# Layer 0 of a four-layer graph network: its opening work reordered over the engines

## The edit

The arithmetic stays the same but for the first two broadcasts of beta, which read `beta` itself in f32 in place of its two parts. The members' mask is made after the layer norm, and its transposes follow those of the normed rows. The first two row blocks of the adjacency are turned and copied out ahead of `agg`, the others later than before; blocks 2 and 4 to 7 all go through `ps_c`. `zc` of pairs 0 and 1 stands between the steps of the softmax over hyperedges. GpSimd forms beta's low part and `share`. All eight `degree` sums stand in the loop over pairs, one in every second pass from the seventh on.

```diff
@@ -78,7 +78,7 @@
     by_rows = lambda t: t.rearrange("p (j m n) -> p m j n", j=2, n=F)
-    turned_into = (ps_a, ps_b, ps_a, ps_d, ps_b, ps_c, ps_c, ps_c)
+    turned_into = (ps_a, ps_b, ps_c, ps_d, ps_c, ps_c, ps_c, ps_c)
     w_st, both_st = flat(w_hl[:, 0:2]), flat(w_hl[:, 1:3])
@@ -158,6 +158,16 @@
                 .then_inc(S["spread"], 1)
+            pool.wait_ge(S["spread"], 3)
+            for q, c in enumerate(halves):
+                pool.wait_ge(S["bhi"], q + 1)
+                nc.gpsimd.tensor_tensor(bhl[F:P, c], beta[F:P, c], bhl[F:P, c].bitcast(F32), ALU.subtract)\
+                    .then_inc(S["blo"], 1)
+            pool.wait_ge(S["beta"], 2)
+            pool.wait_ge(S["blo"], 2)
+            nc.gpsimd.tensor_scalar(share[:], share[:], sign[:, 0:1], 0.5, ALU.mult, ALU.add)\
+                .then_inc(S["shared"], 1)
+            pool.wait_ge(S["shared"], 1)
             for s in range(PAIRS):
@@ -201,6 +211,13 @@
 
+            def early_b_in(s):
+
+                for rows, c in zip(rows_of, halves):
+                    last = nc.tensor.matmul((ps_a, ps_b)[s][:, c], flat(sel[rows, s]).bitcast(F32), beta[rows, c],
+                                            start=True, stop=True)
+                last.then_inc(S["b_in"], 1)
+
             def keep_busy(to, times):
@@ -210,10 +227,6 @@
             keep_busy(ps_d[:, 0:P], 4)
-            after("hmask")
-            for k in range(NT):
-                last = nc.tensor.transpose(ps_d[0:E, k * P:(k + 1) * P], mask_rows[:, k, :], ident[:])
-            last.then_inc(S["hm_turned"], 1)
             after("spread")
@@ -223,8 +236,10 @@
                 last.then_inc(S["xt"], 1)
-            after("w_copied")
-            keep_busy(ps_b[:, 0:P], 4)
+            after("hmask")
+            for k in range(NT):
+                last = nc.tensor.transpose(ps_d[0:E, k * P:(k + 1) * P], mask_rows[:, k, :], ident[:])
+            last.then_inc(S["hm_turned"], 1)
             after("v_lo")
@@ -238,21 +253,20 @@
             product(ps_b, w_st, (xhh, xll)).then_inc(S["ht"], 1)
+            after("xw_out")
+            turn_rows(0, ("hn_out", 1))
             after("alex")
...
             last.then_inc(S["al_turned"], 1)
+            turn_rows(1, ("ht_out", 1))
             after("al_out")
-            after("hn_out")
             after("const", 8)
...
             last.then_inc(S["agg"], 1)
-            after("xw_out")
-            turn_rows(0, ("hn_out", 1))
             after("agg_d")
             nc.tensor.transpose(agg_turned, flat(agg_d[0:E]), ident[0:E, 0:E]).then_inc(S["agg_back"], 1)
-            turn_rows(1, ("ht_out", 1))
             after("late_in", 5 * 16)
@@ -260,24 +274,24 @@
             nc.tensor.matmul(se_ps, av_rep[:], u_t[:], start=True, stop=True).then_inc(S["se"], 1)
-            turn_rows(2, untied(0))
+            after("selectors", 2)
+            after("beta", 2)
+            after(*untied(0))
+            early_b_in(0)
+            after(*untied(1))
+            early_b_in(1)
+            turn_rows(2, ("tanh_b", 2))
             turn_rows(3, ("lc", 1))
-            turn_rows(4, untied(1))
+            turn_rows(4, untied(2))
             after("blo", 2)
-            after("selectors", 2)
-            after(*untied(2))
-            b_in(0)
-            turn_rows(5, ("tanh_b", 2))
+            after("zc_done")
+            b_in(2)
             after(*untied(3))
...
             last.then_inc(S["c_turned"], 1)
-            after(*untied(4))
-            b_in(1)
-            turn_rows(6, untied(5))
-            after("zc_done")
-            b_in(2)
+            turn_rows(5, untied(4))
 
@@ -294,11 +308,12 @@
                 if s == LAG:
-                    turn_rows(7, untied(6))
+                    turn_rows(6, untied(5))
                 if s + 1 < PAIRS:
...
                 if s == LAG + 1:
+                    turn_rows(7, untied(6))
                     after("split", 2)
@@ -383,7 +398,8 @@
             after("x_in", 16)
-            norm.on_vector(dve, x, hx, pair, mask_members)
+            norm.on_vector(dve, x, hx, pair)
+            mask_members()
             after("v_hi")
@@ -408,13 +424,13 @@
             after("agg_inv")
-            ts(agg_d[:], agg_ps.unsqueeze(1).broadcast_to([P, 2, F]), agg_inv[:, 0:1], None, ALU.mult)\
-                .then_inc(S["agg_d"], 1)
             after("late_in", 5 * 16)
...
             ts(age[:], age_raw[:], agg_inv[:, 0:1], 0.5, ALU.mult, ALU.mult).then_inc(S["age"], 1)
+            ts(agg_d[:], agg_ps.unsqueeze(1).broadcast_to([P, 2, F]), agg_inv[:, 0:1], None, ALU.mult)\
+                .then_inc(S["agg_d"], 1)
             after("he_ex")
@@ -433,13 +449,14 @@
             tt(lc[:], mask_rows[:], se_ps.unsqueeze(1).broadcast_to(wide), ALU.add).then_inc(S["lc"], 1)
+            after("ht_out")
+            after("agg2", 4)
+            zc_step(0)
             after("lc")
...
             tt(lc[:], lc[:], over_e(0), ALU.subtract).then_inc(S["lcs"], 1)
-            for q, c in enumerate(halves):
-                after("bhi", q + 1)
-                tt(bhl[F:P, c], beta[F:P, c], bhl[F:P, c].bitcast(F32), ALU.subtract).then_inc(S["blo"], 1)
+            zc_step(1)
             after("lce")
@@ -448,24 +465,18 @@
                lc_stat[:, 2, :].unsqueeze(2).unsqueeze(3).broadcast_to(twice), ALU.mult).then_inc(S["c_n"], 1)
-            after("ht_out")
-            after("agg2", 4)
-            zc_step(0)
-            after("beta", 2)
-            ts(share[:], share[:], sign[:, 0:1], 0.5, ALU.mult, ALU.add).then_inc(S["shared"], 1)
+            zc_step(2)
 
...
                 if q == 0:
-                    zc_step(1)
                     after("chi", 1)
...
                 tt(chl[F:P, c], ps_d[F:P, c], chl[F:P, c].bitcast(F32), ALU.subtract).then_inc(S["clo"], 1)
-            zc_step(2)
 
@@ -545,7 +556,6 @@
             fn(w_t[:], ps_b[0:F, 0:P], ACT.Copy).then_inc(S["w_copied"], 1)
-            fn(norm.early[:], eps[:], ACT.Exp)
             after("v_ready")
@@ -558,6 +568,7 @@
                 fn(al[:, c], ps_b[0:E, c], ACT.Prelu, alpha=0.2).then_inc(S["lean"], 1)
+            fn(norm.early[:], eps[:], ACT.Exp)
             after("peak")
@@ -566,8 +577,8 @@
             fn(h_t[:], ps_b[:], ACT.Copy).then_inc(S["ht_out"], 1)
-            for k in range(2):
-                degree(k)
+            untie(0)
+            untie(1)
             after("agg_back")
@@ -577,37 +588,34 @@
             fn(u_t[:], u_ps, ACT.Tanh, bias=fcb_col[:, 0:1]).then_inc(S["ut_out"], 1)
-            untie(0)
             for q, c in enumerate(halves):
...
                 fn(bhl[:, c], beta[:, c], ACT.Copy).then_inc(S["bhi"], 1)
-            untie(1)
+            untie(2)
+            after("agg2", 4)
+            relu_step(0)
+            exp_step(0)
             after("lcs")
             fn(lc[:], lc[:], ACT.Exp).then_inc(S["lce"], 1)
-            untie(2)
             untie(3)
+            relu_step(1)
+            exp_step(1)
             untie(4)
-            untie(5)
-            after("agg2", 4)
-            relu_step(0)
             after("c_turned")
...
             fn(chl[:, halves[1]], ps_d[:, halves[1]], ACT.Copy).then_inc(S["chi"], 1)
-            exp_step(0)
-            untie(6)
-            after("blo", 2)
-            for s in range(1, PAIRS + 1):
+            for s in range(2, PAIRS + 1):
                 if s < PAIRS:
                     relu_step(s)
-                if s == 1:
-                    exp_step(1)
                 if s == 2:
-                    untie(7)
-                if s >= 3:
+                    exp_step(2)
+                if 2 <= s <= 4:
+                    untie(s + 3)
+                if s >= 4:
                     exp_step(s - 1)
-                if s % 3 == 2 and 5 <= s <= 20:
-                    degree(s // 3 + 1)
+                if s % 2 == 1 and 7 <= s <= 21:
+                    degree((s - 7) // 2)
                 if s == LAG + 3 + APART * (NT - 1):
```

## The program it belongs to

```python
def _L0_gnn_ref(x, H, adj, nhid, W, W_ind, a_node, a_gn, a_ge, fcW, fcb, av):
    h = x @ W
    maskEN = H.T                                   # 64 hyperedges x 1024 nodes
    s = jax.nn.leaky_relu(h @ a_node, 0.2)
    logits = jnp.where(maskEN[None, :, :] > 0, s[:, None, :], NEG)
    alpha = jax.nn.softmax(logits, axis=-1)        # over nodes
    agg = jnp.einsum('ben,bnf->bef', alpha, h)
    beta = jax.nn.sigmoid((h @ a_gn)[:, None, :] + (agg @ a_ge)[:, :, None])
    all_he = beta[..., None] * h[:, None, :, :] + (1.0 - beta[..., None]) * agg[:, :, None, :]
    deg = jnp.maximum(adj.sum(-1), 1.0)[:, None]
    industry = jnp.einsum('nm,bmf->bnf', adj / deg, x @ W_ind)
    all_he = jax.nn.elu(all_he)
    he = jax.nn.elu(agg)
    se = attn_scores(he)                           # tanh(f @ fcW + fcb) @ av
    logits2 = jnp.where(H[None, :, :] > 0, se[:, None, :], NEG)
    coefs1 = jax.nn.softmax(logits2, axis=-1)      # over hyperedges
    g = jnp.einsum('bne,benf->bnf', coefs1, all_he)
    ...                                            # industry and g are mixed by a softmax of two
```

## Baseline

| what | value |
|---|---|
| time before, median of 3 runs | 416.23 us (416.0 to 417.12) |
| span of the profiled execution, slowest core | 415.6 us (cores: 411.4 to 415.6) |
| PE busy | 384.0 us (92%) |
| DVE busy | 312.5 us (75%) |
| ACT busy | 304.5 us (73%) |
| POOL busy | 164.1 us (39%) |
| POOL L163, the sums of the 32 pairs | 75.8 us, 2395 ns each |
| first and last start of L163 on that core | 33.71 us; the last two, back to back, from 112.55 us |

### Its profile

The page is one execution under the profiler, slowest core; times in us unless marked ns, Lnnn a source line. Parts: engine busy times, 40 slices in busy tenths (PEclk is TensorE's granted clock), DMA queues, the critical chain, the costliest instruction groups (busy, mean ns, idle before and its releaser), DMA issues.

```text
span 415.6 us, 8060 instructions; the slowest of 8 cores (411.4 to 415.6 us)
## 1 busy us (share of the span) xinstructions
PE 384.0 (92%) x3160; PEld 203.0 (49%) x3160; DVE 312.5 (75%) x572; ACT 304.5 (73%) x477; POOL 164.1 (39%) x140
## 2 busy tenths in 40 slices
PE   6877999999997889999999999999999899889974
PEld 6763334333445344545444444545443366666853
DVE  3689899999866897777778777878614866785693
ACT  4799799999835597686768676767744857976892
POOL 3305799999920554353435344444500001000003
PEclk9978999999999999999999999999999999999898
DMA  5790000000000000000000000000000000000001
GB/s 136 229 191 8 0 2 0 0 2 0 1 2 1 0 2 2 2 2 2 1 2 2 2 2 0 2 2 2 1 2 0 2 2 2 0 2 2 2 1 27
DMA packets 9333, 6.58 MB, mean 16 GB/s; under 512 B 7120, under 2 KB 8272, under 8 KB 9296
## 3 DMA queue, kind: packets, MB, share of 16 engines
q1 hardware_dynamic: 9296, 6.07, 6.2%
HBM read 5.81 MB, written 0.26 MB: 15 GB/s over the span
## 4 chain that ended last, share of the span: by engine, by line
PE 47%; DVE 11%; ACT 6%; issue 3%; DVEq 0%; POOL 0%; ACTq 0%
PE bank L717 12%; PE bank L875 11%; PE bank L690 8%; DVE l_prob L662 5%; PE bank L729 4%; ACT l_prob L1734 2%; PE bank L1499 2%; PE bank L905 2%; PE bank L1558 2%; DVE l_pt L709 2%; ACT l_prob L1728 1%; PE bank L1543 1%; ACT l_prob L669 1%; PE bank L892 1%; PE bank L866 1%
## 5 line engine op out<-in xcount | busy, mean ns | idle before, releaser
L680 POOL TENSOR_SCALAR l_prob<-l_prob,l_rowinv 128x1024 f32<-128x1024 f32 x64 | 71.6, 1119 | 90.1 <-DVE l_rowinv L676 88.2
L669 ACT ACTIVATE l_prob<-l_prob,l_negmax 128x1024 f32<-128x1024 f32 x72 | 82.4, 1146 | 32.0 <-DVE l_negmax L662 32.0
L662 DVE CUSTOM_DVE_ANT_0 l_prob<-bank,mask 128x1024 f32<-128x1024 f32 x72 | 87.4, 1217 | 12.9 <-PE bank L875 11.7
L163 POOL TENSOR_TENSOR l_r<-l_r,l_ex 128x1024 f32<-128x1024 f32 x32 | 75.8, 2395 | 23.4 <-ACT l_ex L542 23.3
L690 PEld LDWEIGHTS bank<-ident,l_prob 64*128 64x128 f32 x1152 | 44.5, 138 | 53.1 <-issue 35.1
L709 DVE COPY l_pt<-bank 128x512 f32<-128x512 f32 x72 | 49.4, 686 | 26.3 <-PE bank L690 26.3
L875 PE MATMUL bank<-y,xt 64*128 64x512 f32 x256 | 63.4, 606 | 0.9 <-DVE l_negmax L662 0.6
L702 ACT ACTIVATE l_pt<-bank 128x512 f32<-128x512 f32 x72 | 42.5, 590 | 18.2 <-PE bank L690 17.4
L690 PE MATMUL bank<-ident,l_prob 64*128 64x64 f32 x1152 | 49.8, 225 | 4.0 <-DVE l_pt L709 3.5
L717 PE MATMUL bank<-l_pt,twin 128*64 128x512 f32 x224 | 52.6, 600 | 0.0
L536 ACT ACTIVATE l_r<-l_zc,l_nagg 128x1024 f32<-128x1024 f32 x32 | 36.7, 1146 | 7.1 <-DVE l_zc L378 7.0
(11 more groups left out here) (299 smaller groups left out, 563.7 us busy)
## 6 DMA issues: line engine op xcount, KB each, us to landing
pairs<-in_adj_dram SPq DMA_DIRECT2D x4, 1024.0 KB, 11.6
l_ww<-in_L_gnn_Wh_dram SPq DMA_DIRECT2D x2, 256.0 KB, 15.8
x<-in_x_dram SPq DMA_DIRECT2D x1, 256.0 KB, 3.2
l_r<-in_L_gnn_H_dram SPq DMA_DIRECT2D x1, 256.0 KB, 4.0
l_wo<-in_L_gnn_W_out_dram SPq DMA_DIRECT2D x1, 256.0 KB, 15.1
out_dram<-x SPq DMA_DIRECT2D x1, 192.0 KB, 2.3
l_w_in<-in_L_gnn_W_dram SPq DMA_DIRECT2D x2, 32.0 KB, 2.6
l_fcw<-in_L_gnn_fcW_dram SPq DMA_DIRECT2D x2, 32.0 KB, 5.6
```

The source lines that it names most:

```text
L163: nc.gpsimd.tensor_tensor(r[s % 4][:], r[s % 4][:], ex[s % 2][:], ALU.add).then_inc(S["t_done"], 1)
L662: self.nc.vector.tensor_tensor_reduce(out=self.prob[i % 4][:], in0=score, in1=mask, scale=-1.0, scalar=3.0e38, op0=ALU.add, op1=ALU.min, a ...
L669: self.nc.scalar.activation(self.prob[i % 4][:], self.prob[i % 4][:], ACT.Exp, bias=self.negmax[:, c], scale=-1.0, accum_out=self.rowsum[: ...
L680: self.nc.gpsimd.tensor_scalar(self.prob[i % 4][:], self.prob[i % 4][:], self.rowinv[:, i % 4:i % 4 + 1], 1.0, ALU.mult, ALU.mult).then_in ...
```

## On the chip

The edit cost 1.6% of the run time.

The changed kernel takes 423.63 us (423.49 to 424.91, 4 runs) against 416.68 us for the kernel before, measured beside it (416.0 to 417.47). The ratio is 1.0161, 95% interval 1.0136 to 1.0185: slower by about 6.9 us. A kernel's time is the median of its runs in the usual state; one run of the kernel before, at 439.79 us with one die at a lower clock, is left out. The profiled execution has a span of 421.8 us on its slowest core, core 7.

A forecast was written before the change was run, and what follows sets the result against it. The loop over pairs was taken to set layer 0's end, by how soon it comes into step and how often GpSimd waits: 416.2 - 1.3 + 1.7 + 1.0 = 417.6 us, between 413.5 and 420.3.

The forecast's parts named there:

- the last block's new wait: First pairs, layer 0: last adjacency block turned (0.71 us) and copied (1.00 us) later, bsum following; claimed +1.7 us.
- the opening: Layer 0 up to the first products u: the members' mask loses VectorE's 1.65 us wait, partly given back; claimed -1.3 us.
- two takers: Opening: node softmax's transposes follow a turned block, age steps precede agg's division; claimed to give back some gain, unsized separately.
- the denser degree sums: Loop over pairs: two more ScalarE degree sums, GpSimd waiting 0.4 us for each of eight, not 0.36 for six; claimed +1.0 us.

## Looking back

### Why the prediction was wrong

**The main cause.** The adjacency's last block is turned and copied out too late, behind the sixth broadcast of beta and the fifth relu. `bsum`, the next matmul into the same bank, waits for it, and `hlin`, VectorE's step on its result, and every later pair wait for `bsum`. That delay alone, put into the kernel before, took it from 416.4 to 422.2 us (ratio 1.0110, interval 1.0084 to 1.0135). With the last three blocks brought forward and all else as changed, the kernel took 418.8 us in place of 423.6 us (ratio to before 1.0051 in place of 1.0161). A second loss stands ahead of it: the softmax over hyperedges, and with it the first product `u`, came late. That one is traced below, but no run sets its price apart from the clock's.

**That the last block's new wait would cost time: right; its size, 1.7 us: wrong.** The forecast added up one turn (0.71 us) and one copy (1.00 us), both at full clock, and put the clock at nothing. Two cores, one of the kernel before and one of the same kernel with only the last block later, reach the first `u` within 0.3 us of each other; the wait then cost 4.1 us. Of these, 1.7 us are the turn and the copy as priced, 0.4 us the turn at half clock, 0.2 us the two hand-overs between TensorE and ScalarE, and 1.8 us the half clock of the matmuls before and behind them. The moved turn had filled a gap of TensorE: without it seven of eight cores were granted 0.66 from 35 to 50 us, where seven had 1.00 before. That the one caused the other is read from the order in time and from all cores alike; no run filled the gap with other work. In the changed kernel itself the way from the first `u` to `hlin` grew from 3.5 to 7.6 us (medians of eight cores).

**That the opening would bring 1.3 us by the first products `u`: wrong in sign.** There the changed kernel was 2.2 us late on the median core (39.2 against 37.0 us) and 3.4 us late on the profiled slowest cores. The mask did wait less (0.51 us in place of 1.65 us on those cores), but the gain went where the forecast had named two takers and kept too much: 0.4 us were left behind the transposes of the node softmax, nothing behind the age steps, and the exponential on agg started at 21.09 us in both. Then came what the forecast had left out. TensorE waited in the gaps that the first two blocks had filled, its clock was 0.67 in place of 1.00 between 20 and 25 us, and the two f32 broadcasts took 2.08 and 1.92 us. The softmax's subtraction on VectorE, now behind the first `zc`, ended 3.1 us later. ScalarE stood for 4.34 us in front of block 2's copy, and the softmax's exponential, next in its order after the first relu and exponential, started 5.9 us later. The first `zc` came 3.0 us sooner and the first `u` 3.4 us later. Yet the late softmax alone isn't what the time shows: with the softmax put back ahead of the pairs the kernel took 423.1 us, while its median core's span fell by 2.3 us (419.9 to 417.6 us) and its slowest core's by 0.5 us only.

**That the denser degree sums would cost 1.0 us: right in kind, 0.7 us measured** on the profiled cores, from the fifth sum of GpSimd to the second last (64.87 us before, 65.54 us after). This wasn't isolated by a run.

**The sum.** Slower was forecast, and slower it was, but 6.9 us and not 1.4 us. On the median core of the profiled executions 2.2 us were lost up to the first `u` (forecast: 1.3 us won), 4.1 us from there to `hlin` (forecast: 1.7 us lost) and 0.8 us from there to the last sum (forecast: 1.0 us). So two terms failed, the opening's and the last block's. Of the 6.9 us, 4.6 us went away with the last three blocks brought forward, but not all of that in layer 0: there the last sum ended 2.6 us sooner on the median core, and on the slowest core the span behind that sum was 1.6 us shorter (296.4 against 298.0 us). The other 2.3 us lie in the opening and the loop together; three runs that went at them (the softmax first beside the earlier blocks, 419.4 us; unused matmuls in TensorE's waits, 425.5 us; beta's high half alone, 419.6 us) moved the clock as well as what they meant to move, so how the 2.3 us divide stays open. The parts don't add up either: moving one shifts the stretches of low clock.

### What to carry to other kernels

Before an operation is moved, look at what it fills where it stands: the turn that left TensorE's gap cost more by the clock (about 2.2 us) than the 1.7 us of turn and copy for which it was priced. Follow a shared bank to its last early user and price the delay there at the clock that TensorE has then (the turn took 1.12 us in place of 0.71 us), since an early first step gains nothing while the bank's next owner waits. Judge an experiment by the spans of all cores, as one of eight with a low clock can hide a gain that the median core shows.

### What the runs showed of the hardware

The granted clock moved more than expected with small changes of order. In the kernel before, seven of eight cores had 1.00 between 35 and 50 us; with the one block moved, seven had 0.66 and one 0.77. The Trainium skill, TensorE: Matmul & The Clock Gate, "What's actually happening", says that the throttled state is the default and that activity releases it; the runs agree in direction, as in the kernel with unused matmuls TensorE's clock stood at 0.50 after a stretch of waiting, 30 to 35 us (0.67 us busy), and at 1.00 while the unused matmuls filled its waits from 20 to 25 us.

The layers behind layer 0, which no kernel here changed, didn't take the same time either. From the second last sum of GpSimd to the end of the span it was 303.1 us on core 2 of before (112.55 to 415.6 us) and 301.1 us on core 1 of the changed kernel with the last blocks sooner (115.92 to 417.0 us). Stretches of the kernel before show where: on core 2

```profile
385.00:390.00 5.00, 5.00 (x43) 4.81 (x43) 2.37 (x5) 3.20 (x5) 0.00 (x0) 0.72 0.00 0
```

the clock fell to 0.72 for a while; on the other kernel's core 1 it was 1.00 there. From the end of the last sum to the end of the span it was 298.4 us on the median core of before and 296.4 us with the last blocks sooner. So some 2 us of a difference between two kernels can come from layers that neither touches: in that profiled execution the second last sum is still 4.6 us later than before on the median core (114.9 against 110.3 us), though the time is only 2.3 us longer.
